# Order of the opening stage (norms, GpSimd queue, warming transposes) and place of two weight loads in an attention and expert block

**Profiler page.** The page is one execution under the profiler, slowest core; times in us unless marked ns, Lnnn a source line. Parts: engine busy times, 40 slices in busy tenths (PEclk is TensorE's granted clock), DMA queues, the critical chain, the costliest instruction groups (busy, mean ns, idle before and its releaser), DMA issues.

```text
span 158.1 us, 3883 instructions; the slowest of 8 cores (156.6 to 158.1 us)
## 1 busy us (share of the span) xinstructions
PE 139.3 (88%) x1473; PEld 96.7 (61%) x1473; DVE 102.6 (65%) x297; ACT 79.0 (50%) x152; POOL 56.2 (36%) x121
## 2 busy tenths in 40 slices
PE   0369998999999999999998999899899999997833
PEld 0348876888557676575456667576676766674521
DVE  3779776314697976967997777787897311315462
ACT  3136888853114323232376677757477566663210
POOL 4474954995003142301733332223223330231100
PEclk9999999999999999999999999999999999999995
DMA  5899757456996244544556369200000000000003
GB/s 146 239 274 348 214 157 195 134 154 118 270 228 168 70 117 102 67 52 119 156 136 137 91 170 283 92 2 4 4 1 0 7 4 0 4 0 2 4 0 133
DMA packets 16137, 17.40 MB, mean 110 GB/s; under 512 B 2862, under 2 KB 12590, under 8 KB 15862
## 3 DMA queue, kind: packets, MB, share of 16 engines
q1 hardware_dynamic: 16118, 17.14, 41.4%
HBM read 7.93 MB, written 0.52 MB: 53 GB/s over the span
## 4 chain that ended last, share of the span: by engine, by line
PE 64%; DVE 18%; ACT 7%; DMA 4%; issue 2%; POOL 1%; SPq 1%; DVEq 0%; ACTq 0%
PE banks L1140 10%; PE banks L1144 9%; PE banks L1174 9%; PE banks L1189 8%; PE banks L1197 5%; PE banks L1079 5%; PE banks L1074 5%; DMA ks<-in_x 4%; DVE junk L825 4%; PE banks L1147 4%; DVE junk L816 2%; PE banks L1096 2%; PE banks L1235 2%; ACT pt L707 2%; DVE mx L819 2%
## 5 line engine op out<-in xcount | busy, mean ns | idle before, releaser
L707 ACT ACTIVATE pt<-banks 128x512 f32<-128x512 f32 (+5 forms) x72 | 40.0, 598 | 18.8 <-PE banks L1174 18.7
L582 POOL TENSOR_SCALAR_AFFINE_SELECT pt<-pt 32x128 f32<-32x128 f32 x64 | 18.8, 300 | 43.2 <-ACT pt L707 42.6
L1174 PEld LDWEIGHTS banks<-qs,ks 106*128 106x128 bf16 x288 | 19.6, 98 | 9.9 <-issue 4.8
L1174 PE MATMUL banks<-qs,ks 106*128 106x128 bf16 (+7 forms) x288 | 23.9, 220 | 0.9 <-ACT pt L707 0.5
L825 DVE CUSTOM_DVE_ANT_0 junk<-banks,strip 128x512 bf16<-128x512 f32 x32 | 21.5, 687 | 4.3 <-PE banks L1079 4.2
L1189 PE MATMUL banks<-pt,vg 128*32 128x128 f32 (+7 forms) x576 | 23.0, 276 | 0.2 <-POOL pt L582 0.2
L1189 PEld LDWEIGHTS banks<-pt,vg 128*32 128x32 f32 x576 | 15.3, 109 | 5.8 <-POOL pt L582 0.7
L1079 PE MATMUL banks<-ks,qs 96*128 96x512 bf16 x48 | 18.5, 390 | 0.2
L816 DVE CUSTOM_DVE_ANT_0 junk<-banks,block_strip 128x128 bf16<-128x128 f32 (+3 forms) x32 | 15.4, 487 | 4.3 <-PE banks L1074 3.6
L542 POOL TENSOR_TENSOR w_lo<-ks,w_hi 128x512 fp32r<-128x512 f32 x8 | 10.4, 1296 | 16.9 <-ACT w_hi L607 16.8
L911 DVE SCALAR_TENSOR_TENSOR rest<-banks,bias_qk,split 128x512 f32<-128x512 f32 (+1 forms) x12 | 7.9, 660 | 12.4 <-ACT split L623 12.4
(11 more groups left out here) (111 smaller groups left out, 226.7 us busy)
## 6 DMA issues: line engine op xcount, KB each, us to landing
ks<-split SPq DMA_DIRECT2D x48, 128.0 KB, 2.5
ks<-in_x SPq DMA_DIRECT2D x8, 256.0 KB, 7.1
qs<-split SPq DMA_DIRECT2D x24, 64.0 KB, 2.0
ks<-in_wk SPq DMA_DIRECT2D x4, 256.0 KB, 7.2
ks<-in_wq SPq DMA_DIRECT2D x4, 256.0 KB, 5.4
ks<-in_wv SPq DMA_DIRECT2D x1, 1024.0 KB, 9.2
wo_sb<-in_wo SPq DMA_DIRECT2D x1, 1024.0 KB, 10.0
xq_sb<-in_xq SPq DMA_DIRECT2D x2, 256.0 KB, 4.1
```

The source lines that it names most:

```text
L582: pool.affine_select(out=blk, in_=blk, compare_op=ALU.is_ge, fill=0.0, base=0, pattern=[[0, HG], [1, OWN]], channel_multiplier=-1).then_in ...
L707: act.activation(dst, src, ACT.Exp, scale=Q_SCALE).then_inc(s_exp, 1)
L1174: m = pe.matmul(dst, ks(t)[0:ROWS, j, kb * P:(kb + 1) * P], qs[0:ROWS, t, j, q0:q1], start=True, stop=True)
```

**Starting point.**

| what | us |
|---|---|
| three runs | 160.78, 163.60, 164.67 (median 163.6) |
| the profiled execution | 159.86 |
| its span on the slowest core | 158.1 (other cores from 156.6) |
| TensorE, VectorE, ScalarE, GpSimd busy | 139.3, 102.6, 79.0, 56.2 |
| first real TensorE instruction | 6.34 |
| first projection starts / fourth starts | 9.7 / 24.87 |
| first step of attention scores | 83.5 |
| Wo's load: issued / from issue to landing | 90.45 / 10.0 |

**Task.**

```python
# x: (2, 1024, 512); 32 heads of 16; 8 experts of rank 16, two chosen
def _layernorm(x, axis=-1, eps=1e-05):
    m = jnp.mean(x, axis=axis, keepdims=True)
    v = jnp.var(x, axis=axis, keepdims=True)
    return (x - m) / jnp.sqrt(v + eps)

q = (x @ Wq.T + bq)      # k and v likewise, split into heads
scores = jnp.einsum('bhqd,bhkd->bhqk', q, k) / math.sqrt(hd)
scores = jnp.where(causal, scores, -jnp.inf)
att = jax.nn.softmax(scores, axis=-1)
out = jnp.einsum('bhqk,bhkd->bhqd', att, v) ... @ Wo.T + bo
...
h = jnp.einsum('nd,erd->ner', flat, A)
hw = h * w[:, :, None]   # w: softmax gates of the two best experts
out = jnp.einsum('ner,eor->no', hw, Bm) * SCALING

x = x + attention(_layernorm(x));  x = x + experts(_layernorm(x))
```

**Change tried.**

- TensorE transposes the identity matrix 20 times before its first tile, into a bank that is not yet used, and 10 times more behind the transposes of tiles 0 and 1.
- ScalarE, not VectorE, normalises tile 2.
- The shifts (minus mean times inverse deviation) that ScalarE's normalisation needs are computed by GpSimd, each right behind its inverse deviation, and no more by VectorE. GpSimd does all eight inverse deviations in order, with the low parts of the first two weights behind tiles 2 and 5 and those of the next two at the end.
- SyncE issues Wo's load behind the last of the q and k weights (`load_weight(7)`), into a buffer that takes the place of the normalised tiles; it was issued after the last projection. The loads of the expert weights come behind the third set of max rows and no more ahead of it.

```diff
-ACT_NORMS = (4, 5, 6, 7)
+ACT_NORMS = (2, 4, 5, 6, 7)
...
+LOW_AFTER = (2, 5)
...
+        wo_sb = sb("wo_sb", [P, KC, D])
         pt = sb("pt", [P, PB, HG, NQ])
...
-        wo_sb = sb("wo_sb", [P, KC, D])
...
             load_weight(7)
+            sp.wait_ge(s_xT, TT)
+            sp.dma_start(wo_sb[:, :, :], wo).then_inc(s_wo, 16)
             move_parts(8)
...
-            sp.dma_start(wo_sb[:, :, :], wo).then_inc(s_wo, 16)
+            load_max_rows(sp, 2)
             sp.dma_start(down_sb[:, :, :], down).then_inc(s_late, 16)
             sp.dma_start(lb_sb[:, :], lb).then_inc(s_late, 16)
-            for r in range(2, len(ROWSETS)):
+            for r in range(3, len(ROWSETS)):
                 load_max_rows(sp, r)
...
-            for i in range(3):
+            def shift(i):
+
+                pool.wait_ge(s_rstd, inverted(i))
+                pool.tensor_scalar(ln_shift[:, i:i + 1], ln_mv[:, i:i + 1, 0], ln_rstd[:, i:i + 1], -1.0, ALU.mult, ALU.mult).then_inc(s_ln, 1)
+
+            for i in range(TT):
                 inverse_deviation(i, i + 1)
-            weight_low(0)
-            inverse_deviation(3, 4)
-            inverse_deviation(4, 5)
-            inverse_deviation(5, 6)
-            weight_low(1)
-            inverse_deviation(6, 7)
-            weight_low(2)
-            inverse_deviation(7, 8)
-            weight_low(3)
+                if i in ACT_NORMS:
+                    shift(i)
+                if i in LOW_AFTER:
+                    weight_low(LOW_AFTER.index(i))
+            for n in range(len(LOW_AFTER), STAGE):
+                weight_low(n)
...
             def normalise_x(i):
                 act.wait_ge(s_ln, ACT_NORMS.index(i) + 1)
-                act.wait_ge(s_xT, i - XB + 1)
+                if i >= XB:
+                    act.wait_ge(s_xT, i - XB + 1)
...
             xT_high(1)
+            normalise_x(2)
             xT_high(2)
...
             x_moments(3)
-            normalise_x(2)
             xT_low(1)
             x_moments(4)
             normalise_x(3)
+            xT_low(2)
             x_moments(5)
-            shift(4)
-            xT_low(2)
             xT_low(3)
-            shift(5)
             x_moments(6)
             x_moments(7)
-            shift(6)
...
             xT_low(5)
-            shift(7)
             part_3(0)
...
             pe.wait_ge(s_pool, IDENT_CONSTS)
+
+            def keep_warm(n):
+                for _ in range(n):
+                    pe.transpose(banks[:, PROJ_BANK + PROJ_BANKS - 1, 0:P], ident[:, :], ident[:, :])
+
+            keep_warm(20)
...
                     for i in TILES_AT.get((u, q), ()):
                         transpose_normed(i)
+                    if (u, q) == (0, 0):
+                        keep_warm(10)
```

More of the change, by code:

```diff
@@ L747, in moments @@
                 dve.bn_aggr(ln_mv[:, m, :], ln_stat[:, k, :]).then_inc(s_aggr, 1)
[L749 to L753, removed]
             def xT_low(i):
```

**After the run.** The edit saved 1.6% of the run time.

The changed kernel takes 158.12 us (median of four runs, 157.82 to 158.19). The ratio to the kernel before is 0.984 (95% interval 0.981 to 0.987), so about 2.5 us less than the 160.4 to 160.8 us of the runs of before that the ratio compares; some longer executions of the kernel before (up to 164.67 us) were left out of it as disturbed, and no trace of one of them was kept. The profiled executions took 159.86 us before and 158.19 after, the slowest core's spans 158.1 and 156.5.

What follows compares the result with a forecast made beforehand. The first 25 us, a chain through all engines, then gapless TensorE, bound the kernel. Savings 0.5 + 0.6 + 0.2 = 1.3 us took 163.6 to 162.3; an undisturbed run near 159 drew the forecast to 161.6, between 158.6 and 164.4.

Steps and rivals of the forecast that it cites:

- Wo brings nothing: Late kernel: TensorE waits for no load there, so moving Wo's load to near 57 us gains nothing by itself.
- 0.5 for the first projection: Opening: warm TensorE shortens tile 3's transposes (0.96 to 0.66 us), tile 2 clears their way; first projection ends 0.5 us sooner.
- 0.2 for the gap before tile 6: Opening, TensorE's gap before tile 6: shift 6, ready early on GpSimd, no longer holds up ScalarE; another 0.2 us won.
- 0.6 for the wait before the fourth projection: Opening: TensorE's 0.63 us wait for the last transposed tile goes once GpSimd has the shift ready early; 0.6 us won.
- The first two steps: Opening: first projection ending some 0.5 us sooner, and 0.2 us from the gap before tile 6.
- The third: Opening: moved shifts close the wait before the fourth projection, 0.6 us.
- TensorE left no gap from 25 to 45 us: After the opening: TensorE 20.00 us busy of 20, so an earlier fourth projection passes to the end.
- The way I named to slower: Warming transposes end 0.7 us after first tile, third projection waits, Wo delays buffer-freeing moves: 1 to 2 us, for 165.
- a late weight residual: Third projection: waits for GpSimd's third weight residual, behind two more inversions; part of the 1 to 2 us slower case.

**Why the prediction was right in direction and too small.**

**The measured time and the forecast.** I forecast 161.6 us and 1.3 us saved, within 2% at a chance of 0.83. It was faster by 1.6%, so within 2%, but 2.5 us were saved and 158.12 lies just below my range of 158.6 to 164.4. My 161.6 was a middle between two starting points, 163.6 (the median of three runs of the kernel before) less 1.3, and 159 for a run without disturbance. From the 160.4 to 160.8 us that the ratio compares, 1.3 us less would have been about 159.3, so 1.2 us of the miss are the change's effect and the rest is the starting point.

**The main cause that I missed.** I said that Wo brings nothing, since TensorE waits for no load late in the kernel. That step failed. The 2.5 us came from two causes: the faster opening, 0.9 us, and Wo's early place, which takes away a pause of TensorE near 100 us; Wo put back alone cost 1.3 us, more than the opening gained. Instructions come in by the same 16 DMA engines as data, in pieces of 0.02 MB. The kernel before loaded Wo (1 MB) and the expert weights around 90 us, the engines were 85 to 99% busy from 90 to 98 us on core 3, and a piece needed near 100 us began only at 97.7 to 98.2 us on four cores: these lost 0.5 to 1.1 us between two matmuls that wait for nothing. With Wo near 55 us the piece begins by 92.6 us and no core stops. The runs show it from both sides. The load moves alone, on the kernel before, gave 159.82 us (ratio 0.996). The change with both loads put back took 161.93 us, not faster than before in spite of an opening over 1 us faster, with gaps of up to 2.37 us; some 2 us of it are a fall of the granted clock to half on one core behind its gap. With Wo alone put back it took 159.46 us, with the expert weights alone put back 157.90. So moving the expert weights was not needed. That the piece is what TensorE waits for is inferred, from two things: thirty more transposes at the start moved the gap 29 matmuls forward in the program, and on all 23 cores that were held up in any trace TensorE went on 2.2 to 2.7 us after the piece began, be the gap short or long. What delays the piece's beginning has no record of its own; that it is Wo's transfer rests on the runs with Wo moved and put back.

**The opening was sized about right, with one step wrong.** I gave it 1.3 us: 0.5 for the first projection by a warm TensorE and an earlier tile 2, 0.2 for the gap before tile 6, and 0.6 for the wait before the fourth projection, which the moved shifts were to close. The fourth projection started 0.9 us earlier. The first two steps held and gave more than I said: inside the first projection the transposes of tile 4 started at 14.36 us in the median, not 15.04, and the last tile's at 21.54, not 22.48, and no core waits before tile 6. The third failed: TensorE still waits 0.69 us in the median before the fourth projection (0.62 before). The shift indeed shrank from 1.25 us on VectorE to 0.27 on GpSimd, but a later subtraction of VectorE now runs beside GpSimd's and takes 1.84 us for 0.69, which holds up ScalarE. Nor did the warming transposes start the fourth projection earlier: with the thirty transposes left out the last tile came 0.3 us later, but that subtraction took 0.71 to 0.85 us, the wait fell to 0.08, and the fourth projection started at 23.22 us, against 23.52 with them. With them alone on the kernel before it started at 24.32, against 24.38. So the gain is that of the reordered norms (tile 2 on ScalarE, the shifts on GpSimd, GpSimd's new order); no run separates these.

**If the warming transposes pay, they pay elsewhere.** Without them the kernel took 158.59 us, 0.5 more, with ratios to the kernel before of 0.990 (0.985 to 0.994) and 0.984 (0.981 to 0.987), so the difference is not secured. What the trace shows lost is a wait of 0.2 to 0.4 us near 124 us for the last max rows, whose two issues by SyncE take 1.6 to 2.3 us instead of 1.14 when an instruction piece begins 0.4 to 0.8 us behind the first. Thirty more transposes at the start move that piece out of the way. On the kernel before, where Wo is late, the same thirty transposes made the gaps longer: 1.0 to 1.8 us on six cores.

**What held.** TensorE left no gap from 25 to 45 us, so the earlier start passed on. Wo near 55 us hurt nothing that shows in the time: the mask and max rows were issued at 60.45 and 65.08 us, against 60.84 and 65.92 before, and only two cores waited for max rows, 0.4 us near 91 us. The way I named to slower (warming that runs past the first tile, a late weight residual) came to almost nothing: on the slowest core warming ended at 6.5 us and the first tile was there at 6.8, and on the others its transposes started at 6.2 to 6.6 us (6.2 to 6.4 before).

**What is open.** Why an instruction piece slows SyncE's issues near 121 us. Why the clock fell on one core and not on two others with longer gaps. And how the 2.5 us split: in the two traced executions the slowest cores differ by 1.17 us from the opening and 0.5 from the gap near 100 us, but the opening moved by only 0.9 in the median, and the other executions have no traces. At the end, too, the granted clock falls on every core (0.50 to 0.85 between 154 and 157 us before, 0.50 to 0.61 after), and by the traces the last 30 us differ by about 1 us from core to core, before and after the change alike; the slowest core of either trace is among the long ones.

**What to carry to other kernels.**

Read all cores, not only the slowest, and look for idle time of the bottleneck engine inside a group of instructions that wait for nothing, marked "issue", or for such a group that takes longer than on other cores: when it sits at the same instruction on several cores, look at the instruction queue and at which large loads run then. Place a large load where the DMA engines have room and no instruction piece is due, even if nobody waits for the load. And when a few added instructions change the time, check where the gaps moved before crediting what they were meant to do.

**What the runs showed of the hardware.**

- Instruction pieces (0.02 MB) share the DMA engines with data. With Wo and the expert weights loading, a piece began 3 to 6 us later than with both moved (94.7 to 97.2 us against 90.2 to 92.6 over the eight cores), and TensorE stood for up to 2.37 us. Every core held up went on 2.2 to 2.7 us after the piece began.
- Such a gap can cost twice: after windows with 1.14 us of work in 2, the granted clock fell to half for nearly 7 us on one core, and that core ended 2.1 to 2.6 us behind two others with longer gaps, which kept the clock. With Wo alone put back the same followed a gap of 1.88 us on one core.
- An operation of 128x1 elements took 1.25 us on VectorE beside a subtraction of GpSimd, and 0.14 us without it; the same on GpSimd took 0.27. A subtraction of 128x512 elements took 1.84 us on VectorE beside two of GpSimd's, and 0.69 behind them.
- Two DMA issues of SyncE took 1.64 to 2.31 us together on the 19 cores where an instruction piece began 0.36 to 0.76 us behind the first, and 1.12 to 1.14 on the 45 where none did.
- TensorE's first matmuls of 128x256 took 0.30 us each without the warming transposes (four in 1.20 us) and 0.18 with them (0.71), although the granted clock reads 1.00 in both.
